# Asking for a tile's rows one step sooner, with one more row buffer

## The chip, the cores and the metric
The kernel runs on one core of one Trainium2 chip. The metric is the device time of one execution in microseconds (us), the median of several runs. The engines have names of their own: PE is TensorE (PEld its weight loads), DVE is VectorE, ACT is ScalarE, POOL is GpSimd and SP is SyncE, which here only issues transfers and waits.

## The reference
The input x has 16 batches of 512 rows of 128 numbers, 8192 tokens in all. A graph layer with a full 512 x 512 matrix for each batch comes first, then a mixture of 8 experts, of which each token goes to its two best:

```python
x = x + _L0_gnn_ref(_layernorm(x), adj, weight, bias)     # adj @ (x @ weight) + bias
x = x + _L0_ffn_ref(_layernorm(x), Wr, br, ln_g, ln_b, W1, b1, W2, b2)
# _L0_ffn_ref:
probs = jax.nn.softmax(xt @ Wr + br, axis=-1)
top_p, top_idx = jax.lax.top_k(probs, 2)
weights = top_p / top_p.sum(axis=-1, keepdims=True)
h = gelu(xe @ W1[e] + b1[e]);  y = h @ W2[e] + b2[e]      # for each expert e, H = 512
out = (weights[:, :, None] * sel).sum(axis=1)             # sel: y of the two chosen experts
```

## The kernel before
The first part (up to some 172 us) does the graph layer, the normalisation and the routing. Each token's row (its scale, its indices, the normalised values and the running sum, 260 numbers) is scattered to a region of `rows_a` in DRAM that belongs to one of its two experts. The weights of each expert are split into a high and a low part and stored as `w1_dram` and `w2_dram`, 512 KB each. A small table `tab` in SBUF holds four words for each tile: the first row, the expert, whether the expert differs from that of two tiles before, and a count to wait for.

The second part is a loop over 44 tiles in two passes of 22 (`VT` = 22). A full tile has 512 rows (520 KB), a short one 256 (260 KB). Short and full alternate in tiles 4 to 15 of the first pass (even tiles short) and in tiles 33 to 43 of the second (odd tiles short). The first pass reads from `rows_a` and scatters to `rows_b`; the second reads from `rows_b` and scatters to the output.

For each tile TensorE transposes the rows (`turn_x`, L705, into `psX`), VectorE splits them into high and low (`split_x`, L1133), TensorE multiplies by the first weights (`up`, L716 to L718: 12 matmuls), ScalarE applies the activation, the result is split again (L560, L1145, L1147), TensorE multiplies by the second weights (`down`, L728 to L730: 12 matmuls), ScalarE adds the bias (L566), TensorE transposes back (`turn_y`, L738), VectorE adds to the row in place (`finish`, L1152), and GpSimd scatters 128 rows at a time (L1216, L1220). The order on TensorE is written out by hand: `up(t + 1)`, `turn_x(t + 2)`, `turn_y(t - 1)`, `down(t)`.

SyncE issues every transfer into SBUF, in the order of its program. In step t it asks for the rows and the biases of tile t+3 (`fetch`, L394 and L396, into buffer `xt[n % NS]` and `bbuf[n % NS]`), waits for `up(t + 1)` and asks for the first weights of tile t+3 (L388), reads the four table words of tile t+4 (`entries`), waits for `down(t)` and asks for the second weights of tile t+2. Weights go to two buffers each in turn, and a load is skipped on the chip when the expert in the buffer is the right one (0.07 to 0.10 us of issue instead of some 0.34). In steps 2 to 8 SyncE also stores padding rows to `rows_b` (`pad_b`, L425); their places are read in step 2. The rows of tiles 0 to 2 (`EARLY` = 3) are asked for ahead of the loop, as the scatters of the first part land.

`fetch(n)` waits for the scatters out of its buffer (`sent`, L434), and in the second pass also for a count of first-pass tiles that have landed (`carried`), which GpSimd raises and whose target is the fourth table word. Tile 22 is asked for at the end of step 19.

Of the kernel before, what the change touches and what calls it, by code (L numbers as in the profile page):

```python
# [27 lines left out]
def build(nc, x, adj, gnn_w, gnn_b, wr, br, ln_g, ln_b, w1, b1, w2, b2, out):  # L28
# [11 lines left out]
    VT = (TOK - (E - 1)) // TILE + E - 1  # L40
# [5 lines left out]
    TILES = K * VT  # L46
# [2 lines left out]
    WA = 4 + 2 * D  # L49
    WB = 2 + 2 * D  # L50
    BW = HC + 1
    NS = 7
    RING = 4
    NOWHERE = 1 << 20
    MAGIC = 0x5F3759DF
# [3 lines left out]
    with ctx:  # L59
        def sb(name, shape, dt=FP32, stack=ctx):  # L60
            return stack.enter_context(nc.sbuf_tensor(name, shape, dt))

        def sem(name):
            return ctx.enter_context(nc.semaphore(name))
# [101 lines left out]
        w2buf = [sb(f"w2buf{s}", [P, 2, HC * D], FP32R) for s in range(2)]  # L166
        bbuf = [sb(f"bbuf{s}", [P, BW]) for s in range(NS)]
        xt = [sb(f"xt{s}", [P, J * WA]) for s in range(NS)]

# [4 lines left out]
        def parts(t):  # L174

            return J // 2 if is_short(t) else J
# [7 lines left out]
        def tile_rows(t):  # L184
            w = WA if t < VT else WB
            return xt[t % NS][:, 0:parts(t) * w].rearrange("p (j c) -> p j c", c=w)

# [69 lines left out]
        w2_in = [sem(f"w2_in{s}") for s in range(2)]  # L257
        xt_in = [sem(f"xt_in{s}") for s in range(NS)]
        bias_in = [sem(f"bias_in{s}") for s in range(NS)]
        xt_turned = sem("xt_turned")  # L260
# [8 lines left out]
        summed = sem("summed")  # L269
        sent = [sem(f"sent{s}") for s in range(NS)]  # L270
        carried = sem("carried")
# [9 lines left out]
        EARLY = 3  # L281
# [19 lines left out]
        def sent_to(t):  # L301

            return 16 * sum(parts(i) for i in range(t % NS, t + 1, NS))

        def load_words(engine, words, bounds):

            _, values = nc.values_load_multi_w_load_instructions(
                words, [engine], min_val=min(lo for lo, _ in bounds), max_val=max(hi for _, hi in bounds))
            return [v.with_bounds(min_val=lo, max_val=hi) for v, (lo, hi) in zip(values, bounds)]
# [6 lines left out]
        def _(sp):  # L316
# [57 lines left out]
            def entries(t):  # L374

                return load_words(SP_ENGINE, tab[t % VT:t % VT + 1, t // VT, :],
                                  ((0, DUMMY), (0, E - 1), (0, 1), (0, 1) if t < VT else (1, VT + 1)))

            def load_w(t, dram, buf, sems):
                s = t % 2  # L380
                _, e, new, _ = of[t]
                dst = buf[s][:, :, :].rearrange("p a n -> p (a n)").bitcast(FP32)
                src = dram[bass.ds(e, 1)].rearrange("o p n -> p (o n)")
                if t % VT < 2:
                    sp.dma_start(dst, src).then_inc(sems[s], 16)
                else:

                    sp.dma_start(dst, src, cond=new, bounds_check="skip_entire_dma").then_inc(sems[s], 16)  # L388

            def load_rows(t):  # L390
                s = t % NS
                row, e = of[t][0:2]
                dram = rows_a if t < VT else rows_b
                sp.dma_start(tile_rows(t).rearrange("p j c -> p (j c)"),  # L394
                             dram[bass.ds(row, size(t)), :].rearrange("(p j) c -> p (j c)", j=parts(t))).then_inc(xt_in[s], 16)
                sp.dma_start(bbuf[s][:, :], bpack[:, bass.ds(e, 1), :].rearrange("p o b -> p (o b)")).then_inc(bias_in[s], 16)  # L396
# [6 lines left out]
            of = {}  # L403
# [19 lines left out]
            def pad_b(e):  # L423
                n = pad_rows(e, 1)
                sp.dma_start(rows_b[bass.ds(pad_b_at[e - 1], n), :].rearrange("(p j) c -> p j c", j=n // P),  # L425
                             pad_tile[:, 0:n // P, 0:WB]).then_inc(pads_b, 16)

            def fetch(n):
                if n == VT:
                    sp.wait_ge(pads_b, 16 * (E - 1))  # L430
                if n >= VT:
                    sp.wait_ge(carried, of[n][3])
                if n >= NS:
                    sp.wait_ge(sent[n % NS], sent_to(n - NS))  # L434
                load_rows(n)

            sp.wait_ge(h_done, HC)
            load_w(2, w1_dram, w1buf, w1_in)
            for t in range(TILES):

                if t + 3 < TILES:
                    if t + 3 != VT:
                        fetch(t + 3)
                    sp.wait_ge(h_done, HC * (t + 2))
                    load_w(t + 3, w1_dram, w1buf, w1_in)
                if t + 4 < TILES:
                    of[t + 4] = entries(t + 4)
                if t + 2 < TILES:
                    sp.wait_ge(y_done, t + 1)
                    load_w(t + 2, w2_dram, w2buf, w2_in)  # L450
                if t + 3 == VT:
                    fetch(VT)
                if t == 2:
                    pad_b_at = load_words(SP_ENGINE, pad_row[0:1, 1, 1:E], ((0, DUMMY - TILE),) * (E - 1))
                if 2 <= t < 1 + E:
                    pad_b(t - 1)
# [798 lines left out]
```

## Time and profile before

| | |
|---|---|
| median of 3 runs | 469.81 us (467.88 to 474.8) |
| profiled execution | 469.38 us |
| its span, first to last instruction | 467.6 us |
| mean granted TensorE clock, share of full speed | 0.946 |
| TensorE busy | 401.4 us (86%) |
| VectorE busy | 362.1 us (77%) |
| ScalarE busy | 261.3 us (56%) |
| GpSimd busy | 227.0 us (49%) |
| moved by DMA | 111.39 MB, mean 238 GB/s |

The busy times are of the span. The loop over tiles begins at some 173 us and takes the rest, so a share of the whole span says little about it; the views by stretch do.

### The profile page before, as it was taken

The page shows a single profiled execution, that of the slowest core. Times are in us where ns is not written, and L with a number is a line of the kernel's source. Part 1 is how long each engine was busy: PE and PEld are TensorE (multiplying, and loading weights), DVE is VectorE, ACT ScalarE, POOL GpSimd, SP SyncE. Part 2 cuts the span into 40 slices and gives each one's busy share as a digit, 9 for nine tenths or more (in the row PEclk, how much of TensorE's full clock was granted, in tenths as well). Part 3 has the DMA queues.
Part 4 walks back from the last instruction along what each step waited for, and adds up shares of the span by engine and source line. Part 5 has one row for each costly group of instructions (what it writes and reads, how often), then busy time and mean ns, then how long its engine had stood idle before and what let it go on. Part 6 is the DMA issues. An engine that isn't in the chain of part 4 may idle for free. (4 is left out here: it accounts for less than half of the span.)

```text
span 467.6 us, 8422 instructions
## 1 busy us (share of the span) xinstructions
PE 401.4 (86%) x2221; PEld 318.5 (68%) x2221; DVE 362.1 (77%) x1248; ACT 261.3 (56%) x505; POOL 227.0 (49%) x232
## 2 busy tenths in 40 slices
PE   3999999999999404699889999996999999899960
PEld 2657677677667403588777888875788888788850
DVE  6568987887877971688788989884899989888960
ACT  3575485575573103375566766662766675577730
POOL 1000145355255455037555655777247777666563
PEclk9999999999999556899999999998999999999995
DMA  7987697897794139735979999996787867878310
GB/s 240 303 270 254 194 344 273 278 348 266 229 350 150 59 101 335 270 93 167 266 231 266 316 296 315 336 291 257 241 270 253 261 212 245 275 236 247 127 39 28
DMA packets 59056, 111.39 MB, mean 238 GB/s; under 512 B 13452, under 2 KB 28510, under 8 KB 59008
## 3 DMA queue, kind: packets, MB, share of 16 engines
q1 hardware_dynamic: 48848, 87.53, 59.2%
q0 software_dynamic: 9152, 21.19, 12.7%
q10 hardware_dynamic: 1008, 2.13, 1.4%
q8 instruction: 18, 0.29, 0.3%
q14 instruction: 30, 0.25, 0.2%
HBM read 91.57 MB, written 37.23 MB: 275 GB/s over the span
## 5 line engine op out<-in xcount | busy, mean ns | idle before, releaser
L1147 DVE TENSOR_TENSOR h_lo<-h,h_hi 128x512 fp32r<-128x512 f32 (+1 forms) x176 | 108.6, 624 | 30.9 <-ACT h_hi L560 27.5
L557 ACT ACTIVATE h<-bank,bbuf 128x512 f32<-128x512 f32 (+1 forms) x176 | 108.4, 628 | 26.5 <-PE bank L718 17.1
L1203 POOL DMA_INDIRECT rows_a<-rows,slot x64 | 64.7, 1010 | 116.1 <-DVE rows L993 90.0
L1216 POOL DMA_INDIRECT rows_b<-xt x76 | 79.8, 1051 | 67.0 <-DVE xt L1152 49.2
L1220 POOL DMA_INDIRECT out_dram<-xt x76 | 80.7, 1061 | 49.8 <-DVE xt L1152 30.3
L716 PE MATMUL bank<-x_hi,w1buf 128*128 128x512 f32 (+1 forms) x176 | 66.4, 378 | 11.3 <-DMA w1buf<-w_dram 7.7
L566 ACT ACTIVATE yT<-bank,bbuf 128x512 f32<-128x512 f32 (+1 forms) x44 | 27.7, 630 | 75.9 <-PE bank L730 75.9
L728 PE MATMUL bank<-h_hi,w2buf 128*128 128x512 f32 (+1 forms) x176 | 67.4, 383 | 0.0
L717 PE MATMUL bank<-x_lo,w1buf 128*128 128x512 f32 (+1 forms) x176 | 65.0, 370 | 0.0
L718 PE MATMUL bank<-x_hi,w1buf 128*128 128x512 f32 (+1 forms) x176 | 65.0, 369 | 0.0
L730 PE MATMUL bank<-h_hi,w2buf 128*128 128x512 f32 (+1 forms) x176 | 63.8, 363 | 0.0
L729 PE MATMUL bank<-h_lo,w2buf 128*128 128x512 f32 (+1 forms) x176 | 63.7, 362 | 0.0
L602 PE MATMUL bank<-adjT,xn 128*128 128x512 f32 x128 | 60.2, 615 | 0.5 <-ACT adjT L481 0.5
L560 ACT ACTIVATE h_hi<-h 128x512 fp32r<-128x512 f32 (+1 forms) x88 | 50.0, 568 | 0.0
L716 PEld LDWEIGHTS bank<-x_hi,w1buf 128*128 128x128 f32 x176 | 34.3, 195 | 19.1 <-DMA w1buf<-w_dram 8.5
L1152 DVE SCALAR_TENSOR_TENSOR xt<-bank,xt 128x128 f32<-128x128 f32 x152 | 43.0, 341 | 4.2 <-PE bank L738 4.2
L593 PE MATMUL bank<-ident,adj_sb 128*128 128x128 f32 x256 | 35.5, 284 | 8.7 <-DMA adj_sb<-in_adj_dram 7.9
L705 PE MATMUL bank<-ident,xt 128*128 128x128 f32 x152 | 25.3, 284 | 20.6 <-DMA xt<-rows_a 19.1
L593 PEld LDWEIGHTS bank<-ident,adj_sb 128*128 128x128 f32 x256 | 30.1, 146 | 18.5 <-issue 18.4
L481 ACT ACTIVATE adjT<-bank 128x512 f32<-128x512 f32 x64 | 34.9, 603 | 12.6 <-PE bank L593 12.6
L1133 DVE CAST x_hi<-bank 128x512 fp32r<-128x512 f32 (+1 forms) x44 | 26.8, 610 | 18.9 <-PE bank L705 18.9
L602 PEld LDWEIGHTS bank<-adjT,xn 128*128 128x128 f32 x128 | 23.9, 197 | 24.9 <-issue 24.9
(200 smaller groups left out, 656.0 us busy)
## 6 DMA issues: line engine op xcount, KB each, us to landing
w1buf<-w_dram SPq DMA_DIRECT2D x44, 512.0 KB
w2buf<-w_dram SPq DMA_DIRECT2D x44, 512.0 KB
adj_sb<-in_adj_dram SPq DMA_DIRECT2D x16, 1024.0 KB, 9.3
xt<-rows_a SPq DMA_DIRECT2D x16, 520.0 KB, 5.5
xt<-rows_b SPq DMA_DIRECT2D x16, 516.0 KB, 5.9
x_ring<-in_x_dram SPq DMA_DIRECT2D x8, 512.0 KB, 9.2
w_dram<-w1pack SPq DMA_DIRECT2D x8, 512.0 KB, 9.3
w_dram<-w2pack SPq DMA_DIRECT2D x8, 512.0 KB, 10.4
```

The costliest lines, as they stand in the source:

```text
L557: act.activation(h[:, c, 0:m], psH[c][:, 0:m], ACT.Gelu, bias=bbuf[s][:, c:c + 1]).then_inc(gelu_done, 1)
L593: last = nc.tensor.transpose(psT[r % 2][:, q * P:(q + 1) * P], adj_sb[g][:, q, r * P:(r + 1) * P], ident[:, :])
L602: last = nc.tensor.matmul(psG[:, :], xn[g][:, r, :], adjT[g][:, r, :], start=(r == 0), stop=(r == Q - 1))
L716: nc.tensor.matmul(psH[c][:, 0:m], hi, x_hi[p][:, 0:m], start=True, stop=False)
L717: nc.tensor.matmul(psH[c][:, 0:m], hi, x_lo[p][:, 0:m], start=False, stop=False)
L718: nc.tensor.matmul(psH[c][:, 0:m], lo, x_hi[p][:, 0:m], start=False, stop=True).then_inc(h_done, 1)
L728: nc.tensor.matmul(psY[:, 0:m], hi, h_hi[p][:, c, 0:m], start=(c == 0), stop=False)
L730: last = nc.tensor.matmul(psY[:, 0:m], lo, h_hi[p][:, c, 0:m], start=False, stop=(c == HC - 1))
L1147: V.tensor_tensor(h_lo[p][:, c, 0:m], h[:, c, 0:m], h_hi[p][:, c, 0:m].bitcast(FP32), ALU.subtract).then_inc(h_split, 1)
L1203: G.indirect_dma_start(out=rows_a, out_offset=bass.IndirectOffsetOnAxis(ap=slot[s][:, t:t + 1], axis=0), in_=rows[s][:, t, :], in_offset=None,
L1216: G.indirect_dma_start(out=rows_b, out_offset=bass.IndirectOffsetOnAxis(ap=index[:, j, :], axis=0), in_=tile_rows(t)[:, j, 2:WA], in_offse ...
L1220: G.indirect_dma_start(out=out, out_offset=bass.IndirectOffsetOnAxis(ap=index[:, j, :], axis=0), in_=sum_of(t, j), in_offset=None, bounds_ ...
```

## The change
The ring of row and bias buffers grows from seven to eight. In step t the rows of tile t+4 are asked for in place of those of tile t+3, and the table words of tile t+5 are read in place of those of t+4. Ahead of the loop the words of tile 4 are read and tile 3 is asked for. At the turn between the passes tile 22 is asked for where it was, and tile 23 directly behind it.

```diff
-    NS = 7
+    NS = 8
...
+            of[EARLY + 1] = entries(EARLY + 1)
+            fetch(EARLY)
             sp.wait_ge(h_done, HC)
             load_w(2, w1_dram, w1buf, w1_in)
             for t in range(TILES):
 
+                if t + 4 < TILES and not VT <= t + 4 <= VT + 1:
+                    fetch(t + 4)
                 if t + 3 < TILES:
-                    if t + 3 != VT:
-                        fetch(t + 3)
                     sp.wait_ge(h_done, HC * (t + 2))
                     load_w(t + 3, w1_dram, w1buf, w1_in)
-                if t + 4 < TILES:
-                    of[t + 4] = entries(t + 4)
+                if t + 5 < TILES:
+                    of[t + 5] = entries(t + 5)
                 if t + 2 < TILES:
                     sp.wait_ge(y_done, t + 1)
                     load_w(t + 2, w2_dram, w2buf, w2_in)
                 if t + 3 == VT:
                     fetch(VT)
+                    fetch(VT + 1)
```

## Rows read from the trace of the kernel before

**Rows 1.** Busy us by stretch: start:end, length, engines (x instructions), TensorE clock, DMA share, GB/s.
```profile
250.00:258.00 8.00, 6.92 (x44) 5.74 (x42) 6.48 (x18) 5.56 (x11) 3.93 (x5) 1.00 1.13 288
...
345.00:400.00 55.00, 55.00 (x285) 46.48 (x284) 49.92 (x108) 35.88 (x63) 38.62 (x35) 1.00 0.77 244
400.00:430.00 30.00, 28.26 (x175) 24.66 (x174) 26.16 (x63) 19.60 (x41) 19.34 (x19) 1.00 0.79 256
```

**Rows 2.** TensorE's timeline: start us, length us, instruction, idle before it and its releaser.
```profile
220.18 0.44 PE L705 MATMUL bank<-ident,xt 128*128 128x128 f32 x2 [0.57 <-DMA xt<-rows_a]
...
225.83 0.66 PE L705 MATMUL bank<-ident,xt 128*128 128x128 f32 x4 [1.92 <-DMA xt<-rows_a]
...
236.98 0.66 PE L705 MATMUL bank<-ident,xt 128*128 128x128 f32 x4 [1.24 <-DMA xt<-rows_a]
...
254.31 0.44 PE L705 MATMUL bank<-ident,xt 128*128 128x128 f32 x2 [0.88 <-DMA xt<-rows_a]
...
269.20 0.66 PE L705 MATMUL bank<-ident,xt 128*128 128x128 f32 x4 [1.27 <-DMA xt<-rows_a]
...
405.56 0.66 PE L705 MATMUL bank<-ident,xt 128*128 128x128 f32 x4 [1.26 <-DMA xt<-rows_b]
...
425.89 0.66 PE L705 MATMUL bank<-ident,xt 128*128 128x128 f32 x4 [0.26 <-DMA xt<-rows_b]
```

**Rows 3.** Timeline of the end: first and last of GpSimd's last scatters.
```profile
445.54 1.16 POOL L1220 DMA_INDIRECT out_dram<-xt  x1 [2.40 <-DVE xt L1152]
...
459.91 0.97 POOL L1220 DMA_INDIRECT out_dram<-xt  x1 [0.30 <-issue]
```

**Rows 4.** SyncE's timeline: requests for rows (L394) and first weights (L388).
```profile
193.83 0.34 SPq L394 DMA_DIRECT2D xt<-rows_a  x1
...
216.47 0.47 SPq L394 DMA_DIRECT2D xt<-rows_a  x1
...
220.76 0.47 SPq L394 DMA_DIRECT2D xt<-rows_a  x1
...
222.19 0.35 SPq L388 DMA_DIRECT2D w1buf<-w_dram  x1
...
246.79 0.48 SPq L394 DMA_DIRECT2D xt<-rows_a  x1
...
248.90 0.99 SPq L388 DMA_DIRECT2D w1buf<-w_dram  x1
```

**Rows 5.** Tile xt, issue to landing: requests of 193 to 195 us, then of 192 to 303.
```profile
DMA to landing us min/median/max: 3.5/3.5/3.5
...
DMA to landing us min/median/max: 2.6/5.2/7.5
```

**Rows 6.** Waits of SyncE from 172 us on: total us, times, longest us.
```profile
SPq L434 <- DMA out_dram<-xt: 0.9, 1, 0.9
```

**Rows 7.** The table words: SyncE's loads, ns min/median/max, first and last start.
```profile
L307 SPq TENSOR_LOAD <-tab x44: 296/307/1038, 170.9 to 432.7; - x44
```

**Rows 8.** TensorE: first instructions of turn_x(3), up(7), up(12), up(23), up(24).
```profile
201.84 0.60 PE L705 MATMUL bank<-ident,xt 128*128 128x128 f32 x4
...
229.33 0.39 PE L716 MATMUL bank<-x_hi,w1buf 128*128 128x512 f32 x1
...
256.44 0.34 PE L716 MATMUL bank<-x_hi,w1buf 128*128 128x256 f32 x1
...
329.73 0.47 PE L716 MATMUL bank<-x_hi,w1buf 128*128 128x512 f32 x1 [0.92 <-issue]
...
335.77 0.39 PE L716 MATMUL bank<-x_hi,w1buf 128*128 128x512 f32 x1
```

**Rows 9.** SyncE's timeline at the turn between the passes.
```profile
312.90 0.48 SPq L385 DMA_DIRECT2D w1buf<-w_dram  x1
...
316.35 0.34 SPq L394 DMA_DIRECT2D xt<-rows_b  x1
...
329.11 0.34 SPq L388 DMA_DIRECT2D w1buf<-w_dram  x1
```

## The prediction
> **What bounds the kernel now.** I first read the table of busy time by stretch. From the second tile on, the kernel is a loop over 44 tiles, and in its quiet stretches TensorE is busy all the time: 55.00 of 55.00 us [rows 1]. So TensorE sets the pace there, and only a gap on TensorE is time that a change on the DMA side can win. In the stretches with short tiles there are gaps: 1.08 us of 8 and 1.74 us of 30 [rows 1].
>
> Second, TensorE's timeline from 192 us on, for the idle time written behind an instruction. Seven gaps end with the landing of a tile's rows (buffer xt), each just ahead of that tile's first transpose: 0.57, 1.92, 1.24, 0.88, 1.27, 1.26 and 0.26 us, for tiles 6, 7, 9, 12, 15, 36 and 40 [rows 2]. Their sum is 7.40 us. The other gaps behind 200 us are two of 0.2 us, the turn from the first pass to the second and the last two tiles, both set by chains of VectorE and ScalarE, which the edit doesn't touch. The gaps before 192 us belong to tiles 0 to 2, whose requests stay where they are.
>
> Third, the tail, to see whether a gap in the loop reaches the end. The last ten scatters on GpSimd run back to back, and the first of them waited 2.40 us for VectorE, which TensorE feeds [rows 3]. So the end hangs on TensorE up to some 444 us, all seven gaps lie before that, and a gap closed moves the end by its whole length unless another opens.
>
> **The change part by part.**
> *The request one step sooner.* In the loop SyncE asks for one tile's rows at the start of a step, then, behind waits, for the first weights of tile t+3 and the second weights of tile t+2. Tile n is now asked for where tile n-1 was. Tile 6 was asked for at 216.47, while its transposes could have begun at 220.18 - 0.57 = 219.61; tile 7 at 220.76, wanted at 225.83 - 1.92 = 223.91 [rows 2, 4]. These leads of 3.1 us each are shorter than a landing, which took 2.6 to 7.5 us, median 5.2, between 192 and 303 us [rows 5]. One step sooner gives tile 7 the request at 216.47: a lead of 7.4 us, or 6.9 once tile 6's gap is gone. Tile 6 moves ahead of the reading of the pad words that today stands between it and tile 5's request. Tile 12 (asked 246.79, wanted 254.31 - 0.88 = 253.43) and the other four win a whole step too, 4 to 6 us on leads of 4 to 7 (each lead is the landing less the gap behind it). Only tile 7, with 6.9 against at worst 7.5, could keep 0.6 us; its landing took 5.07 us with the same pad store in front, so I take 0. Price of this part: -7.40 us, bounds -7.40 and -6.8.
>
> *The buffer.* The eighth buffer keeps the wait for the old scatter on the same tile: in step t, tile t+3 with seven buffers and tile t+4 with eight both wait for tile t-4. So the wait comes at the same point with the same release. Today it cost SyncE 0.9 us once in the whole loop [rows 6]. Cost 0. The one more wait at the very end is for a scatter that landed earlier; cost 0, since the last one is waited for anyway.
>
> *The table words.* Their number is unchanged, 44 loads with a median of 0.307 us and a longest of 1.038 [rows 7]. In the loop they sit where they sat, after a request and before a wait for TensorE. Only at the start is a load put ahead of tile 3's request at 193.83. Lower bound of the delay 0.3 us, upper bound a whole step from 216.47 to 220.76, 4.3 us [rows 4]; with the address arithmetic about it I take 1.5. Tile 3 is then asked for at 195.3 and its transposes start at 201.84 [rows 8]; its own landing took 3.5 us [rows 5], so 3.0 us of cover is left. At the upper bound 0.2 us would be left. Cost 0. If that landing were the stretch's worst, 7.5, the cost would be 1.0 us.
>
> *What stands behind a request on SyncE and in the DMA queue.* The weights. The bytes are the same in all, but a full tile's rows are 520 KB and a short tile's 260, and short and full alternate in tiles 4 to 15 and 33 to 43. Where the weights of an even (first pass) tile follow a request, this was for a short tile and is now for a full one: 260 KB more in front. At 288 GB/s [rows 1] that is 0.92 us, at 256 GB/s 1.04. The other parity gets 260 KB less. The closing of the gaps also shortens the weights' lead. Two places are tight. The weights of tile 7, issued 222.19, are first used at 229.33 [rows 4, 8], but that moves up by 1.92 us: lead 5.2 us, with a short tile now in front. No row has a landing of the weights; the nearest is that of the rows of equal size, so between 0 and 7.5 - 5.2 = 2.3 us is given back, and with the median landing 0. I take 0.3. The weights of tile 12, issued 248.90, are used at 256.44, or 255.56 without tile 12's gap: lead 6.7 us, with a full tile in front now. Here the queue was crowded: tile 12's own rows took 7.5 us, and issuing the weights took 0.99 us where the others take 0.34 [rows 4]. So 0 to 7.5 + 0.92 - 6.7 = 1.7 us; I take 0.9. A lower bound below zero is excluded, since no gap that ends with weights exists after 192 us. Sum given back: 1.2 us, bounds 0 and 4.0.
>
> The trace shows a transfer slowed by what is in flight beside it: the same 260 KB landed in 2.6 us in a quiet place and in 7.5 in the crowded one [rows 5]. The Trainium skill, "DMA: Bandwidth & Descriptors", section "Queues, rings and completion order", says that each DMA engine consumes a ring's descriptors in order. By it, every byte put in front delays the weights in full, and tile 12 gives back the 1.7; without such an order the transfers would share, and it would give back about half. This rule speaks against the change. The row doesn't separate the two, and the terms above don't need it.
>
> *The turn between the passes.* Tile 22 is still asked for at the end of step 19, and tile 23 directly behind it as before. Tile 24's request moves from 316.35 to ahead of the weights of tile 23 (312.90) [rows 9]. It waits for the scatters that it reads from. At 316.35 it was issued, so this wait is over by then; the weights slip by at most 4.0 us and are used only at 329.73 [rows 8], 12.8 us after. Covered. Tile 25's moves from behind to ahead of tile 24's weights (329.11), and now has from about 317 to 329 for its wait. Cost 0; the upper bound stands under the third rival.
>
> **Sum.** 469.38 us (the profiled execution; its span is 467.6 and 1.78 lies around it) - 7.40 + 1.2 = 463.2 us. The profiled execution is 0.4 us below the median of the three runs, 469.81, so the scale is the same. The gain is 1.3%.
>
> **The rivals.**
> First, the weights take the place of the rows. Eight places have real weight loads behind a request that grows by 260 KB: three in the first pass, five in the second. With no slack at any, 8 x 0.92 = 7.4 us comes back and the time stays at 469.4. For it speaks that at 246 to 258 us the whole queue was late, not the rows alone; against it, that no weights were late anywhere after 192 us, though in full tiles they have a step and more. With half of it, 466. It decides from the point where the weights' slack falls under 0.9 us.
>
> Second, the change doesn't do what it says: the earlier request is held by the wait for the old scatter, so the landing doesn't move. Then 469.4. Against it stands the single wait of 0.9 us [rows 6]; for it nothing.
>
> Third, slower. Early in the second pass a request waits until enough tiles of the first pass have landed, and the next weights are queued behind it on SyncE. Tiles 25, 26 and 27 are now asked for one step sooner. If tile 25's condition were met only at its old time, some 331.5, tile 24's weights would go out at 332.5 instead of 329.11 and be wanted at 335.77 [rows 8, 9]: a lead of 3.3 us against at most 7.5, so 4.2 us lost. Tile 26 and 27 could each lose some 3.4 in the same way. Together 11 us: 469.4 - 7.4 + 1.2 + 11 = 474.2. It decides once a condition is met later than about 2 us after the step's start. Against it: tile 24's is met by 316.35, and SyncE recorded no such wait for any tile.
>
> Fourth, a bit more than forecast: the weights give nothing back and the second-pass landings ease too, 461 to 462.
>
> **How the numbers follow.** Chances: forecast 0.60 (462 to 465.5), first rival 0.19 (466 to 469.5), second 0.04, third 0.07 (471 to 476), fourth 0.10 (460.3 to 462). The range runs from 461.0 to 469.5: the first two cases, most of the second rival and half of the fourth, with a run's own scatter of about a microsecond inside it. About 2% is what a measurement of this kernel can tell from no change; its border for faster is at 460.4. The forecast is inside it, so within 2% gets 0.93, faster 0.05 from the low end of the fourth case, slower (over 479.2) 0.02 from the far end of the third.
>
> **What would show it right or wrong.** In the changed kernel TensorE's timeline should have no gap ahead of a transpose that ends with rows after 200 us, and the sum of the seven should be under 1 us. The leads from request to transposes should be 4 to 6 us longer, while the landings stay at a median of 5 to 6. A gap of 0.3 to 2 us ahead of the first matmul that uses the first weights of tile 7 or 12 would show the given-back term; more such gaps, in tiles 10, 14, 35, 37, the first rival. SyncE waits for an old scatter in many steps would show the second, and a late request for tile 25, 26 or 27 with the weights behind it the third. The prediction fails if the timed runs stay within a microsecond of before with the seven gaps gone, since then something else, which I didn't see, takes up the time before 444 us.

## The result, and the profile after

The changed kernel takes 468.07 us (median of 20 runs, 463.47 to 470.38); the kernel before took 470.34 us beside it (20 runs, 466.92 to 474.8). The ratio is 0.9945, with a 95% interval of 0.9922 to 0.9968: a gain of 2.6 us, 1.5 to 3.7, where 6.2 (1.3%) was forecast. The time lies inside the stated range of 461.0 to 469.5. A second set gave 0.9934 (0.9901 to 0.9967). Here and below a ratio is taken from the executions in the faster of a kernel's two states alone, so it isn't exactly the quotient of the two medians. The profiled execution took 466.47 us with a span of 464.7.

TensorE's timeline of the changed kernel, behind 192 us, all gaps of the loop that end with a transfer (start, length, instruction, idle before it and its releaser):

```profile
228.29 0.50 PE L719 MATMUL bank<-x_hi,w1buf 128*128 128x512 f32 x1 [0.77 <-DMA w1buf<-w_dram]
...
243.96 0.39 PE L719 MATMUL bank<-x_hi,w1buf 128*128 128x256 f32 x1 [0.44 <-DMA w1buf<-w_dram]
...
255.72 0.39 PE L719 MATMUL bank<-x_hi,w1buf 128*128 128x256 f32 x1 [1.81 <-DMA w1buf<-w_dram]
```

The seven gaps of [rows 2] are gone, as forecast. In their place are three that end with first weights, at tiles 7, 10 and 12: 3.02 us, where 1.2 was forecast. The second profile of the same kernel has two, at tiles 7 and 12, of 1.31 and 1.99 us, 3.30 in sum. There the gap at tile 12 cost more than its length: behind it TensorE's granted clock was at half (0.50, the level of 1.2 GHz) for some 3.5 us.

```profile
256.50:259.50 3.00, 3.00 (x12) 2.66 (x11) 2.20 (x6) 1.39 (x5) 2.39 (x3) 0.50 1.03 289
```

From the transposes of tile 13 to its first weights it took 4.98 us there, against 3.42 in the first profile, which has no such stretch behind its gap of 1.81 us.

The stretches of [rows 1], read the same way, with the one at 216 us ahead:

```profile
216.00:232.00 16.00, 15.23 (x88) 12.96 (x88) 12.90 (x34) 10.33 (x20) 11.39 (x12) 1.00 0.87 252
...
250.00:258.00 8.00, 6.18 (x46) 5.62 (x45) 6.35 (x16) 5.48 (x12) 4.16 (x4) 1.00 0.97 329
...
345.00:400.00 55.00, 55.00 (x287) 46.52 (x286) 49.17 (x109) 36.52 (x63) 37.92 (x35) 1.00 0.73 240
400.00:430.00 30.00, 29.51 (x179) 25.32 (x178) 27.23 (x66) 20.69 (x43) 20.60 (x21) 1.00 0.78 255
```

The second pass is mended (1.74 us of idle time in the last stretch are now 0.49), and 250 to 258 us is worse: 6.18 us busy instead of 6.92, with the queue at 329 GB/s instead of 288. The landings of the rows, from 172 us on, are harmless now. In this profile none takes as long as the 7.5 of [rows 5], but in the second one the longest takes 9.0:

```profile
DMA to landing us min/median/max: 2.8/4.5/6.1
```

SyncE's timeline around the request for the first weights of tile 7, in place of [rows 4]:

```profile
220.75 0.07 SPq L388 DMA_DIRECT2D w2buf<-w_dram  x1
221.01 0.62 SPq L425 DMA_DIRECT2D rows_b<-pad_tile  x1
221.82 0.48 SPq L394 DMA_DIRECT2D xt<-rows_a  x1
222.44 0.51 SPq L396 DMA_DIRECT2D bbuf<-bpack  x1
223.26 0.35 SPq L388 DMA_DIRECT2D w1buf<-w_dram  x1
```

One instruction follows on the other (the reading of table words between them isn't shown), and in the view of SyncE's waits the stretch from 217 to 250 us is empty: not one wait. So in these steps SyncE's own work, 4.4 to 5.0 us a step, sets when the weights are asked for, not TensorE. Its waits from 192 us on, against [rows 6]:

```profile
SPq L394 <- DMA rows_b<-xt: 2.7, 2, 1.6
...
SPq L434 <- DMA out_dram<-xt: 0.8, 1, 0.8
```

Both rows are the wait for the old scatter out of a row buffer, ahead of a request: 1.6 us at 256 us, 1.1 at 277 and 0.8 once in the second pass, three waits and 3.5 us in place of one of 0.9. The likely reason is that with TensorE ahead of where it was, the scatter is less often there first; no run tests it. No gap follows from them, since the rows have a step to spare. At the turn between the passes, 305 to 318 us, SyncE waited for nothing but TensorE.

The end: GpSimd's last scatter.

```profile
456.50 0.97 POOL L1223 DMA_INDIRECT out_dram<-xt  x1 [0.30 <-issue]
```

It was issued by 457.47, and the span ends 7.23 us later. Before it was 467.6 - 460.88 = 6.72 us [rows 3].

### The profile page after: what moved, and what is told of

Its sections match the earlier page's. It is cut to its first block and busy times, and to the rows that moved or that the text cites. A ratio compares the mean times of both kernels' runs of the same rounds, so it can differ in the third digit from the quotient of the medians.

```text
span 464.7 us, 8423 instructions
## 1 busy us (share of the span) xinstructions
PE 403.2 (87%) x2221; PEld 319.7 (69%) x2221; DVE 361.9 (78%) x1248; ACT 261.6 (56%) x505; POOL 226.4 (49%) x232
## 5 line engine op out<-in xcount | busy, mean ns | idle before, releaser
L719 PE MATMUL bank<-x_hi,w1buf 128*128 128x512 f32 (+1 forms) x176 | 67.2, 382 | 14.0 <-DMA w1buf<-w_dram 10.5
L721 PE MATMUL bank<-x_hi,w1buf 128*128 128x512 f32 (+1 forms) x176 | 65.8, 374 | 0.0
L719 PEld LDWEIGHTS bank<-x_hi,w1buf 128*128 128x128 f32 x176 | 34.3, 195 | 23.8 <-DMA w1buf<-w_dram 12.2
L721 PEld LDWEIGHTS bank<-x_hi,w1buf 128*128 128x128 f32 x176 | 34.5, 196 | 5.7
```

The source lines that it names most:

```text
L719: nc.tensor.matmul(psH[c][:, 0:m], hi, x_hi[p][:, 0:m], start=True, stop=False)
L721: nc.tensor.matmul(psH[c][:, 0:m], lo, x_hi[p][:, 0:m], start=False, stop=True).then_inc(h_done, 1)
```

## The experiments

All ratios are to the kernel before on the same chip. "Gaps" is the sum of TensorE's idle times that end with a transfer, behind the first weights of tile 1 (some 192 us), in the one profile of each run. For five ahead the two medians would give 0.991 where the ratio is 0.9940; such a difference is within the interval.

| kernel | ratio, 95% interval | median us (before beside it) | gaps us |
|---|---|---|---|
| the change | 0.9945, 0.9922 to 0.9968 | 468.07 (470.34) | 3.02 |
| the change again | 0.9934, 0.9901 to 0.9967 | 466.14 (469.19) | 3.30 |
| weights ahead of rows | 0.9917, 0.9883 to 0.9951 | 462.83 (467.71) | 1.18 |
| padding stores behind | 0.9897, 0.9866 to 0.9929 | 463.03 (467.71) | 1.51 |
| both orders | 0.9931, 0.9896 to 0.9966 | 464.96 (469.19) | 2.04 |
| five ahead, nine buffers | 0.9940, 0.9905 to 0.9976 | 463.47 (467.71) | 2.00 |
| padding stores early | 0.9914, 0.9878 to 0.9950 | 463.63 (468.90) | 0.58 |
| the same, weights first | 0.9910, 0.9881 to 0.9938 | 464.39 (468.90) | 0 |
| padding stores by ScalarE | 0.9909, 0.9878 to 0.9941 | 465.42 (469.23) | 2.78 |
| stores early, tiny ones in place | 0.9943, 0.9908 to 0.9978 | 466.67 (469.23) | 1.97 |
| eight buffers, three ahead | 1.0008, 0.9976 to 1.0040 | 467.75 (467.71) | 9.31 |
| three ahead, weights first | 1.0359, 1.0304 to 1.0414 | 486.10 (469.19) | 20.0 |

The times alone tell the versions of the change from before and from "three ahead, weights first", but hardly from one another: most intervals are 0.6% to 0.7% wide. They don't follow the gaps either: with 2.78 us of gaps the ratio is 0.9909, with none it is 0.9910. Which gap closes is read from the profiles, and a kernel's gaps vary from one execution to the next, as the last experiments show.

**Weights ahead of rows.** In each step the two blocks change places:

```diff
-                if t + 4 < TILES and not VT <= t + 4 <= VT + 1:
-                    fetch(t + 4)
                 if t + 3 < TILES:
                     sp.wait_ge(h_done, HC * (t + 2))
                     load_w(t + 3, w1_dram, w1buf, w1_in)
+                if t + 4 < TILES and not VT <= t + 4 <= VT + 1:
+                    fetch(t + 4)
```

> The change, but in each step the first weights of tile t+3 are issued ahead of the rows of tile t+4. Theory A (the weights are late because a request for rows and its issue time now stand in front of them in a crowded stretch): the gaps ahead of the first weights of tiles 7, 10 and 12 (0.77, 0.44, 1.81 us in the changed kernel) close to under 0.5 us in sum, the rows stay on time since they have a whole step more, and the time is 2.5 to 3 us below the changed kernel, some 465.3 or 0.989 of before. Theory B (the chip's queue is at its limit there, so whoever is last waits, in any order): the gaps move to the second weights or to the rows, and the time stays within 1 us of the changed kernel's 468.1. Theory C (the missing time is a start at low TensorE clock, caused by the earlier request of tile 3): the gaps close, but the first tiles stay 1 us late.

The three gaps of weights are gone, and one gap is left, which ends with the rows of tile 13:

```profile
253.69 0.66 PE L708 MATMUL bank<-ident,xt 128*128 128x128 f32 x4 [1.18 <-DMA xt<-rows_a]
```

So the place behind the rows cost the weights their time, and theory A has most of it. The time doesn't decide: 0.9917 lies between the 0.989 of theory A and the change. And more than a third of the idle time came back at the same place in the kernel, 250 to 258 us, on the other transfer, as theory B has it. The first tiles weren't late (tile 3's transposes at 200.84), so theory C isn't needed. At tile 12 the 516 KB store still stood right in front of the weights; only the rows had moved behind them.

**Padding stores behind the weights.**

```diff
                     load_w(t + 3, w1_dram, w1buf, w1_in)
+                if 3 <= t < 2 + E:
+                    pad_b(t - 2)
...
-                if 2 <= t < 1 + E:
-                    pad_b(t - 1)
```

> The change, but each of the seven stores of padding rows moves from the end of a step, ahead of the next step's rows and first weights, to behind the first weights. Theory A: it takes 258 KB (516 KB ahead of tile 12) and some 0.8 us of issue out of the front of the weights of tiles 7, 10 and 12, so their gaps shrink from 3.0 to under 1 us in sum, time 2 us below the changed kernel. Theory B: the same bytes are in flight in the same stretch, so gaps of 2 to 3 us remain somewhere in tiles 7 to 15.

```profile
226.86 0.50 PE L719 MATMUL bank<-x_hi,w1buf 128*128 128x512 f32 x1 [1.09 <-DMA w1buf<-w_dram]
...
257.53 0.47 PE L719 MATMUL bank<-x_hi,w1buf 128*128 128x512 f32 x1 [0.42 <-DMA w1buf<-w_dram]
```

Tile 12's gap closed, tile 7's didn't, and one of 0.42 us opened at tile 13. The sum, 1.51 us, lies between A's 1 us and B's 2 to 3. And this is odd: tile 7's weights were asked for at 220.19 with 258 KB less in front of them, and landed 6.67 us later, against 5.03 in the change (228.29 - 223.26) and 5.58 in its second profile. The store now stood right behind them.

**Eight buffers with three ahead** (`NS = 8` in the kernel before).

> The kernel before with eight row buffers in place of seven and the requests where they were. The buffer itself should cost nothing: 1.000 of before within its interval, the seven gaps ahead of the transposes still there with some 7 us in sum. If the eighth buffer costs something (another layout in SBUF, one more wait at the end, where the changed kernel took 0.5 us longer from the last scatter to the end), this is 0.5 us or more over before.

The ring costs nothing that the timed runs can see. The profiled execution took 473.53 us, 5.8 more than the median of its runs, so its 9.31 us of gaps aren't compared. The end was 7.2 us behind the last scatter.

**Five ahead, nine buffers** (`NS = 9`, `fetch(t + 5)`, words of tile t+6; tiles 3 and 4 asked for ahead of the loop, tiles 22 to 24 at the turn).

> Rows asked for five tiles ahead, nine buffers. With five the parity of full and short tiles in front of the weights is that of three ahead: a short tile in front of the weights of tiles 10 and 12, a full one in front of those of tile 7. If the bytes in front decide (0.9 us for 260 KB), the gap at tile 12 falls from 1.81 to some 0.9, at tile 10 from 0.44 to 0, and at tile 7 it grows from 0.77 to some 1.7. If only the shortened lead decides (the rows no longer hold TensorE up, so it reaches the weights sooner), the three gaps stay within 0.3 us of 0.77, 0.44 and 1.81. No rows are late in either case; time within 1 us of the changed kernel in both.

```profile
224.69 0.50 PE L722 MATMUL bank<-x_hi,w1buf 128*128 128x512 f32 x1 [0.52 <-DMA w1buf<-w_dram]
...
251.54 0.39 PE L722 MATMUL bank<-x_hi,w1buf 128*128 128x256 f32 x1 [1.48 <-DMA w1buf<-w_dram]
```

Tile 7's gap did not grow with 260 KB more in front, it was the smallest of three (0.52, against 0.77 and 1.31 in the two profiles of the change). Tile 12's landing took 7.66 us from its request at 243.88, 1.0 less than in the change (255.72 - 247.07 = 8.65), but its lead was shorter too. The bytes in front explain the one (0.9 us was expected for 260 KB) and not the other. A fifth tile of lead brings nothing: no rows were late at four.

**The change again.**

> The changed kernel once more, on one chip with the others of this set, to narrow its time and to see how far its gaps and its start vary. If the profile of the first run is typical but for its start (up(1) spent 5.3 us from its first matmul to the next transposes, the others 4.2 to 4.5), the sum is -7.4 us of rows, +3.0 of weights, some -0.5 at the turn, +0.4 in small gaps, +0.5 at the end: 4 us, 0.9915 of before. If the late start belongs to the change, it shows again (tile 3's transposes at 202.9 against 199.5 to 201.8) and the ratio is 0.994.

Tile 3's transposes began at 201.61 here, so the late start of the first profile (202.87) doesn't belong to the change; the kernel before has 201.84 in one profile and 202.64 in another. The ratio came out between the two that I had named.

**Both orders together.**

> Both orders together: in a step the first weights, then the rows, then the store of padding rows. If what stood in front was the cause, no gap of over 0.3 us ends with weights or rows after 192 us, and the time is 0.5 to 1.5 us below either alone: some 461.5 to 462.5, 0.987 of before. If the queue itself is full there, a gap of 1 us or more stays in tiles 12 to 15, and the time is that of either alone, 0.990.

```profile
257.93 0.50 PE L719 MATMUL bank<-x_hi,w1buf 128*128 128x512 f32 x1 [1.51 <-DMA w1buf<-w_dram]
```

That is tile 13. With two of 0.29 and 0.24 us on second weights, there are 2.04 us of gaps: no better than either alone, as expected if the queue itself is full there. The three profiles suggest that re-ordering within the crowded stretch mostly chooses who is late.

**Three ahead, weights first** (the kernel before with the two blocks of the first experiment exchanged).

> The kernel before (three ahead, seven buffers) with the weights issued ahead of the rows. It tells the order from the depth. If the order alone were the gain, this is as fast as the change with the weights first, 0.990 of before. I expect the contrary: the request for rows now waits for TensorE's up(t+1) too, 1 to 3 us later at leads of 3 to 7 us, so the gaps ahead of the transposes grow from 7.4 to 12 us or more, and the time is 5 us or more over before, 1.01.

```profile
PE bank L705 <- DMA xt<-rows_a: 13.3, 9, 2.9
PE bank L705 <- DMA xt<-rows_b: 6.7, 7, 2.7
```

Much worse: 20.0 us of waits in 16 places, and 17 us over before, where I had expected 12 and 5. The waits, 13 us more than the 6.7 of before, aren't all of it: the granted clock stood at half for 20 us in all, at three of these waits and at the turn, where the four profiles with the loop of before have 3.4 us, at the turn. Most of the first such stretch, at a wait of 2.67 us that ended at 224.62, ahead of tile 7's transposes:

```profile
224.00:230.00 6.00, 5.38 (x16) 4.51 (x17) 3.50 (x9) 0.00 (x0) 2.99 (x4) 0.50 0.61 196
```

At three ahead the rows had no cover to give, and at four they have. This is what the extra depth is worth: it makes the order free to choose.

**Three idle semaphores; one more last wait; before again.** One profile each.

> The kernel before with three more semaphores that nothing uses. From the end of the last scatter's issue to the end of the span it took 6.72 us with seven buffers, 7.2 with eight, 7.5 with nine. If the number of semaphores sets this, it is 7.2 here; if the layout or the one more wait on GpSimd does, it stays 6.7.

> The kernel before with one more wait of GpSimd at the very end, on a semaphore that it has already waited for. If the wait itself costs the 0.45 us that the ring of eight takes longer behind the last scatter, the span ends 7.2 us behind that scatter's issue; if not, 6.7 as before, and the layout or the other waits of the ring are left as the cause.

> The kernel before, unchanged, for one more profile. Its gaps ahead of transposes summed to 7.4 us in the first profile, and to 5.1 with three idle semaphores. If they belong to the program, this is 7 to 7.5; if they vary from execution to execution by what else is in the queue, 5 to 8, and a forecast from one profile was too sure by about 2 us.

The span ends 6.7 us behind the last scatter in all three. So neither the semaphores nor the wait make the 7.2 of the larger ring. More telling are the gaps: 5.12, 9.02 and 5.32 us (in the order above) in programs whose loop is that of before, whose first profile had 7.40. The kernel before again has eight gaps; these are the four largest:

```profile
221.09 0.44 PE L705 MATMUL bank<-ident,xt 128*128 128x128 f32 x2 [0.68 <-DMA xt<-rows_a]
226.38 0.66 PE L705 MATMUL bank<-ident,xt 128*128 128x128 f32 x4 [1.55 <-DMA xt<-rows_a]
...
268.31 0.66 PE L705 MATMUL bank<-ident,xt 128*128 128x128 f32 x4 [0.99 <-DMA xt<-rows_a]
...
404.12 0.66 PE L705 MATMUL bank<-ident,xt 128*128 128x128 f32 x4 [0.82 <-DMA xt<-rows_b]
```

**Padding stores early.** Two in each of steps 0 to 2, one in step 3; their places are read in step 0.

```diff
-                if t == 2:
+                if t == 0:
                     pad_b_at = load_words(...)
-                if 2 <= t < 1 + E:
-                    pad_b(t - 1)
+                for e in range(2 * t + 1, min(2 * t + 3, E)):
+                    pad_b(e)
```

> The change, with the seven stores of padding rows moved from steps 2 to 8 to steps 0 to 3, two in a step, and their places read in step 0. Steps 0 to 3 load no weights, and the queue moved 101 GB/s there, against 252 to 329 where the pads were. If what is in flight in the crowded stretch makes the weights late, the gaps at tiles 7, 10 and 12 (3.0 to 3.3 us) fall to under 0.5 us in sum with the order unchanged, and the time is some 3 us below the change: 0.987 of before. If only the weights' place behind the rows does it, gaps of 2 us or more stay, and it is 0.993. Reading the places in step 0 costs SyncE 3.8 us where TensorE doesn't wait for it; if it did, tile 4 or 5's rows would be late by 1 to 2 us.

> The same with the weights ahead of the rows. If the crowd was the cause and is gone, the order adds nothing: the same time as with the rows first, within 0.5 us, 0.987 of before. If both matter, no gap ends with a transfer after 192 us here and there are some with the rows first, and this one is 1 us faster.

With the rows first one gap is left, 0.58 us at tile 7; with the weights first none at all. From 232 to 250 us the queue moved 215 GB/s, against 260 in the change:

```profile
232.00:250.00 18.00, 17.67 (x104) 15.08 (x104) 16.71 (x41) 11.71 (x24) 11.43 (x11) 1.00 0.68 215
```

The times followed by less than I expected, 0.9914 and 0.9910 where I had 0.987. I expected 3 us below the change and the profiles' spans do lie 3.1 to 3.8 below its two, but in the timed runs the difference isn't resolved, nor is that between the two orders. Part of the shorter span is no gain of the edit: with the rows first, TensorE's clock stayed at full speed through the turn between the passes, where the first profile of the change has 3.4 us at half.

**What made the weights late: SyncE's time or the bytes.** Both had moved together so far. First the stores by ScalarE, in the same steps, with the same bytes. Their places are read by ScalarE ahead of the loop, so SyncE is rid of that reading too:

```diff
                 copy_yT(t)
+                if 2 <= t < 1 + E:
+                    n = pad_rows(t - 1, 1)
+                    act.dma_start(rows_b[...], pad_tile[...]).then_inc(pads_b, 16)
```

> The change, with the seven stores of padding rows issued by ScalarE in the same steps 2 to 8, and their places read by ScalarE ahead of the loop. The bytes in flight stay the same in the same stretch; SyncE is rid of 0.8 us in each step and of the 3.8 us of reading in step 2. In the changed kernel SyncE had no wait at all between 217 and 250 us, so its own issue time set when the weights were asked for. If that is the cause, SyncE waits again there, the gaps at tiles 7, 10 and 12 sum to under 0.5 us, and the time is 0.987 to 0.990 of before. If the bytes in flight are the cause, 2 to 3 us of gaps stay, and 0.993.

```profile
241.87 0.39 PE L720 MATMUL bank<-x_hi,w1buf 128*128 128x256 f32 x1 [0.22 <-DMA w1buf<-w_dram]
...
254.42 0.39 PE L720 MATMUL bank<-x_hi,w1buf 128*128 128x256 f32 x1 [2.56 <-DMA w1buf<-w_dram]
```

Tile 7's gap is gone, tile 10's is 0.22 (0.44 and 0 in the two profiles of the change), and tile 12's has grown to 2.56: its weights were asked for at 245.01, 2.1 us sooner than in the change, and took 9.41 us. SyncE waits again between 217 and 250 us, 8.2 us in all. The time, 0.9909, is what I had for SyncE as the cause, and the gaps are what I had for the bytes. Then the reverse, the stores early and a store of 8 KB in each place where one had been:

> The change with the padding stores early (steps 0 to 3), as in the earlier run of that kind (one gap of 0.58 us), and with a store of 8 KB to a scratch tensor issued by SyncE in each of the steps 2 to 8 where the padding stores had been. SyncE's issue time of these steps is back (but not the 3.8 us of reading), the bytes are not. If SyncE's time is the cause, the gaps of weights come back, 1.5 to 3 us, and SyncE waits for next to nothing between 217 and 250 us. If the bytes are, the gaps stay at 0.6 us or less.

```profile
230.32 0.50 PE L724 MATMUL bank<-x_hi,w1buf 128*128 128x512 f32 x1 [1.77 <-DMA w1buf<-w_dram]
...
276.58 0.50 PE L724 MATMUL bank<-x_hi,w1buf 128*128 128x512 f32 x1 [0.20 <-DMA w1buf<-w_dram]
```

Tile 12's gap is gone and tile 7's is back. One sign that I had named failed: SyncE still waited for TensorE, 3.9 us between 217 and 250 us. The two tiles side by side, lead (from the request to the moment when TensorE could have used the weights) and gap in us:

| kernel | tile 7: lead, gap | tile 12: lead, gap |
|---|---|---|
| the change | 4.26, 0.77 | 6.84, 1.81 |
| the change again | 4.27, 1.31 | 6.34, 1.99 |
| padding stores by ScalarE | 6.68, 0 | 6.85, 2.56 |
| padding stores early | 5.94, 0.58 | 8.11, 0 |
| stores early, tiny ones in place | 3.64, 1.77 | 7.66, 0 |

So each of the two causes owns a gap. At tile 12 it is the bytes: with the same bytes by another queue the lead was the same and the gap stayed, and in every kernel whose 516 KB store was taken away from in front of it, it closed. In three of these (stores behind, both orders, tiny ones in place) the landing took at most 7.5 to 7.7 us, where the change has 8.65 and 8.33. (With the weights ahead of the rows it closed too, with the store still there.) At tile 7 it is mainly SyncE's own time: the gap closed when SyncE was rid of the stores, or issued the weights first. The last two kernels have the same padding stores in the same places, three of the seven, the 516 KB one among them, in steps 2 and 3 close in front of tile 7's weights; they differ in the tiny stores alone. With these the request came 2.3 us later, counted from tile 3's transposes (21.05 us against 18.74), two tiny stores of 0.6 us among what stood in front of it, while TensorE could have used the weights at the same 24.7. All this rests on one profile of each kernel, and two of the change.

## Why the prediction was right and wrong

**Right: what bounds the kernel, and which gaps would go.** All seven gaps ahead of transposes closed, none in the second pass came back, and the end moved with TensorE. The first tiles and the turn cost nothing, tile 24's request didn't wait, and the third rival, held weights at tiles 24 to 26, did not happen: no gap ends with weights there. The second rival is out too: the waits for an old scatter grew to 3.5 us in all (3.0 in the second profile), but no rows were late by them. The three gaps are where the working and its list of signs had looked: tiles 7, 12 and 10.

The first rival, weights that take the place of the rows, was right in part: the measured time lies in its band (466 to 469.5). But its mechanism, 260 KB more in front, covers only tiles 10 and 12. At five ahead, with a short tile in front again, tile 12's landing was 1.0 us shorter and its gap still 1.48; and tile 7, the other late one, has 260 KB less in front in the change.

**Wrong: the size of what is given back, the term of 1.2 us.** It measured 3.02 and 3.30, inside its bounds of 0 to 4.0. The mechanism was the one named; the sizes were not.
- Tile 7 was taken at 0.3 and measured 0.77 and 1.31. The lead of 5.2 us subtracted tile 7's own gap of 1.92. Tile 6's gap of 0.57 had to come off too: it lies ahead of the request on the clock, but SyncE doesn't follow TensorE there, it runs behind on its own instructions. Counted from tile 3's transposes, the request didn't move (20.35 us before, 20.39 in the change), while TensorE could have used the weights 2.8 us sooner (27.49, then 24.65). The two gaps are 2.5 of these. The measured lead is 228.29 - 0.77 - 223.26 = 4.26 us. The landing, 5.03 and 5.58, was about what the value taken amounts to (5.5).
- Tile 12 was taken at 0.9 and measured 1.81 and 1.99. The lead was right (6.7 forecast, 6.84 measured), the landing was not: 8.65 us (8.33 in the second profile), where the value taken amounts to 7.6 and the upper bound to 8.4. I had split the difference between the ends, though the rows beside it (landing 7.5, issue 0.99 us) pointed to the upper one.
- Tile 10 was named as a sign only and costed at nothing; it measured 0.44 and 0.

**Wrong: -7.40 us as a sure term, with -6.8 as its other bound.** It was the sum of one execution. Four profiles of programs with the loop of before have 7.40, 9.02, 5.32 and 5.12 us, mean 6.7. The change keeps 3.02 and 3.30, mean 3.2. The difference is 3.5 us, with an uncertainty of about 1, since the four spread so far.

**Missed: two small terms.** The larger ring ends 0.5 us later behind the last scatter (7.2 us in every profile with eight buffers, 6.7 with seven), where the prediction had 0. And with the rows on time TensorE now and then waits some 0.17 us at the first matmul of a tile for no transfer. Apart from the turn and the last tiles, these sum to 0.86 and 1.03 us in the two profiles of the change, against 0.38 to 0.61 in the four of before: 0.4 more. (The prediction counted two such gaps in the kernel before; there are three, 0.60 us in sum. It also wrote of ten last scatters back to back, where there are twelve. Nothing hangs on either.)

Together: 3.5 - 0.5 - 0.4 = 2.6 us, against measured 2.6 and 3.1. The spans say the same without this sum: from tile 3's transposes to the end the four profiles of before took 263.5 to 266.8 us, mean 264.9, and the two of the change 261.8 and 262.9, mean 262.3. That it comes out to a tenth is luck, with means of four and of two. The forecast of 6.2 became 2.6 by some 2.0 for the given-back term, 0.7 for the sure term and 0.9 for the missed ones.

The sentence on the Trainium skill ("DMA: Bandwidth & Descriptors", section "Queues, rings and completion order", descriptors of a ring are taken in order) gave 1.7 us for tile 12, which came near the 1.81 measured. The experiments don't bear it out as the whole story: the same stores through ScalarE's queue left tile 12's weights the slowest of all (9.41 us), and the same section says that an engine takes packets from its queues in turn, which agrees with that.

The versions with the padding stores behind, early or by ScalarE, or with the weights ahead of the rows, beat the kernel before by 0.8% to 1.0% (both orders together by 0.7%). That any of them beats the change isn't shown by the timed runs.

## What to carry to other kernels

A gap that is closed shortens the lead of every other transfer behind it: before a deeper prefetch is priced, the lead of each neighbour (request to first use) is worked out again without the gaps, and a request moves with the consumer only if its issuing engine was waiting for the consumer. Where a crowded stretch shows transfers landing late, try first to move bytes that nobody waits for out of it: that left 0.58 and 0 us of gaps here, the new orders within it 1.2 to 2.0, though the timed runs don't tell these kernels apart. And a sum of gaps that end with transfers needs more than one profile: here it varied from 5 to 9 us with the same loop. Nor is a gap's cost always its length: look at the granted clock behind it.

## What the runs showed of the hardware that was not expected

- The bytes that stand in front don't tell how long a landing takes. First weights of tile 7: 5.03 and 5.58 us in two profiles of one kernel, with a 258 KB store in front; 6.67 with it right behind; 4.76 with 260 KB more of rows in front; 6.52 with the stores early. Whether a transfer right behind slows it isn't shown, since one kernel alone varies by 0.6.
- The time from the last scatter to the end of the span goes with the number of row buffers: 6.7 us with seven, 7.2 with eight, 7.5 with nine. One more wait and three more semaphores leave it at 6.7. What in the ring does it stays open; the layout in SBUF and the order of the last waits weren't tried.
- The same program starts its loop at a granted TensorE clock that differs from one execution to another. From 192 to 200 us it was 0.82 of full speed in the first profile of before (tile 3 at 201.84, [rows 8]) and 0.70 in the second (202.64). Over the 16 profiles tile 3 began between 199.54 us, with a clock of 0.98 in these 8 us, and 203.86, with 0.63.
- Behind some waits TensorE's granted clock stands at half (0.50) for 3.4 or 6.8 us, and behind others of like length it doesn't. At the turn between the passes, behind waits of 0.84, 0.84 and 2.15 us, 10 of the 16 profiles have 3.4 us of it, three have 6.8 and three none. Behind a gap in the loop it came in the second profile of the change (1.99 us at tile 12) and not in the first (1.81), nor behind the 2.56 us with the stores by ScalarE.
- The scatter of the timed runs goes with the granted clock: among the 20 of the change the two shortest (463.5 and 463.8 us) have a mean of 0.944, the two longest (470.3 and 470.4) 0.936.
